# Two convolutions with quantization and batch norm: the pass between them reordered

**Profile.** How to read it: one execution, slowest core, us unless ns; L and a number is a source line. 1 busy time by engine, 2 the same in 40 slices (tenths; PEclk the granted TensorE clock), 3 DMA queues, 4 the chain that set the end, 5 groups by cost and what they waited for, 6 DMA issues and landing times.

```text
span 607.3 us, 10605 instructions; the slowest of 8 cores (603.3 to 607.3 us)
## 1 busy us (share of the span) xinstructions
PE 390.5 (64%) x4240; PEld 297.6 (49%) x4240; DVE 512.8 (84%) x841; ACT 265.9 (44%) x246; POOL 286.6 (47%) x265
## 2 busy tenths in 40 slices
PE   0000000000499999999999999999999397888600
PEld 0000000000068777888778787787778265566400
DVE  1099998767979999999999999999999868677392
ACT  0000000000047566576665666756655267566363
POOL 4000000000069999999999999999998200000000
PEclk9999999999999999999999999999999799999865
DMA  8999999999505999999999993000000399999998
GB/s 236 328 341 342 340 340 344 340 345 330 190 1 183 314 313 319 313 340 322 319 335 295 334 314 125 1 2 1 1 2 2 130 299 328 339 335 337 336 358 310
DMA packets 18192, 153.13 MB, mean 252 GB/s; under 512 B 2144, under 2 KB 3296, under 8 KB 7136
## 3 DMA queue, kind: packets, MB, share of 16 engines
q1 hardware_dynamic: 17280, 151.08, 74.4%
q10 hardware_dynamic: 864, 1.39, 0.9%
HBM read 117.14 MB, written 35.32 MB: 251 GB/s over the span
## 4 chain that ended last, share of the span: by engine, by line
PE 57%; DMA 21%; DVE 14%; ACT 3%; issue 2%; POOL 0%; ACTq 0%; DVEq 0%
PE psum L467 22%; PE psum L420 15%; DMA ring<-x 11%; DVE ring L622 9%; PE psum L418 8%; PE psum L490 7%; DMA ring<-y_spill 6%; DMA ring<-gamma_rows 4%; PE psum L449 4%; ACT ring L559 2%; PE psum L455 2%; ACT q L550 1%; DVE ring L659 1%; DVE ring L709 0%; PE psum L399 0%
## 5 line engine op out<-in xcount | busy, mean ns | idle before, releaser
L377 POOL TENSOR_TENSOR ring<-ring 128x392 f32<-128x392 f32 (+1 forms) x128 | 188.8, 1475 | 25.5 <-ACT ring L536 16.3
L523 ACT ACTIVATE q<-ring,numbers 128x1680 uint16<-128x1680 f32 (+1 forms) x62 | 105.5, 1702 | 120.1 <-DVE numbers L666 120.1
L467 PE MATMUL psum<-q,w_t 128*128 128x196 f16 x1520 | 155.0, 250 | 0.0
L536 ACT COPY ring<-psum 128x588 f32<-128x588 f32 (+1 forms) x128 | 92.9, 726 | 116.9 <-PE psum L455 68.8
L358 POOL TENSOR_TENSOR ring<-q 128x420 f16<-128x420 f16 (+1 forms) x65 | 59.8, 920 | 162.6 <-DVE q L689 162.6
L467 PEld LDWEIGHTS psum<-q,w_t 128*128 128x128 f16 x1520 | 134.2, 96 | 0.1
L709 DVE BATCH_NORM_STATS2 ring<-ring 128x6 f32<-128x392 f32 x256 | 131.2, 552 | 0.0
L702 DVE CUSTOM_DVE_ANT_0 ring<-psum,ring 128x784 f32<-128x784 f32 x128 | 122.5, 957 | 4.8 <-POOL ring L377 2.9
L622 DVE TENSOR_REDUCE ring<-ring 128x1 f32<-128x3136 f32 x29 | 97.8, 3413 | 15.2 <-DMA ring<-x 15.2
L420 PE MATMUL psum<-u,w_t 128*128 128x392 f16 x256 | 87.0, 340 | 2.2 <-DVE u L678 2.2
L490 PE MATMUL psum<-q,w_t 128*32 128x392 f16 x1536 | 75.5, 351 | 18.9 <-issue 11.4
(11 more groups left out here) (90 smaller groups left out, 303.3 us busy)
## 6 DMA issues: line engine op xcount, KB each, us to landing
ring<-x SPq DMA_DIRECT2D x47, 1568.0 KB, 32.2
y_spill<-ring SPq DMA_DIRECT2D x18, 1568.0 KB, 14.6
ring<-y_spill SPq DMA_DIRECT2D x18, 1568.0 KB, 24.6
out<-ring SPq DMA_DIRECT2D x14, 392.0 KB, 7.9
ring<-x SPq DMA_DIRECT2D x12, 392.0 KB, 24.3
ring<-x_own SPq DMA_DIRECT2D x3, 1568.0 KB, 41.0
ring<-w ACTq DMA_DIRECT2D x2, 576.0 KB, 21.7
ring<-x_own SPq DMA_DIRECT2D x1, 980.0 KB, 37.9
```

The lines of the kernel that those rows point to most:

```text
L377: nc.gpsimd.tensor_tensor(here[:, 0:2 * rows].rearrange("p (r k) n -> p r k n", k=2), here[:, 2:4].rearrange("p (r k) n -> p r k n", r=1). ...
L467: mm = pe.matmul(bank, w1_t[:, ODD_ROW * row + 5 * k + weight, :], rows(c, row + 2 * k)[:, :, AT_COL[at_col]:AT_COL[at_col] + W2], start=( ...
L523: nc.scalar.activation(pixels(p, lo, hi), pixels_in(p, lo, hi), ACT.Identity, bias=v("raised"), scale=v("x_steps")).then_inc(q_ready, 1)
L536: nc.scalar.copy(shared[:, g % 2, 2:2 + parts], shared_psum[:, g % 2, 0:parts]).then_inc(shared_out, 1)
```

**Starting point.**

| what | value |
|---|---|
| median of 3 runs | 608.21 us (607.73 to 608.7) |
| profiled execution, and its span on the slowest core | 609.21 us, 607.3 us |
| VectorE, TensorE, ScalarE, GpSimd busy | 84%, 64%, 44%, 47% |
| reloads of stored images | 18 of 1568 KB, 24.6 us from issue to landing (median) |
| first part of x for the last pass (`x_early`), `same_channel` | 588 KB, 76 KB |
| last matmuls of the first convolution issued | near 474 us |
| last two combines start | 473.17 and 475.02 us |
| idle time of VectorE ahead of the combine at 473.17 | 0.48 us, ended by GpSimd |
| scale and bias of the second convolution's input ready | 483.4 us |
| last store issued | 597.7 us |

**Reference program.**

```python
def _quant_ste(x, bits):              # 8 bits
    n = float(2 ** (bits - 1) - 1)
    s = jnp.max(jnp.abs(x)) + 1e-12   # one range for the whole tensor
    return jnp.round(x / s * n) / n * s

def _qconv(x, w):                     # 3x3, padding 1
    return conv(_quant_ste(x, 8), _quant_ste(w, 8))

def _bn(x, gamma, beta):              # mean and variance over images and pixels
    mean = jnp.mean(x, axis=(0, 2, 3), keepdims=True)
    var = jnp.var(x, axis=(0, 2, 3), keepdims=True)
    return (x - mean) * jax.lax.rsqrt(var + EPS) * gamma + beta

# x: 32 images x 128 channels x 56 x 56, float32
identity = x
out = jax.nn.relu(_bn(_qconv(x, w1), gamma1, beta1))
out = _bn(_qconv(out, w2), gamma2, beta2)
return jax.nn.relu(out + identity)
```

**Patch.** The statistics of the first 31 images are merged into one triple (count, mean, variance times count) while the last image is still being convolved; at the end one aggregate takes this triple and the eight sets of the last image. For the last two chunks the statistics of the chunk before come ahead of the combine. The first shift is computed while TensorE does the fold for the range. SyncE issues `same_channel` after the last shared matmuls, `x_early` after the last own matmuls, and the first reload in two parts: the 2,996 floats of each partition that were work space for buffers read up to the last combine, then, after the aggregate, the other 140. The first slot that is given back is reloaded in two halves, each after one engine has read its half.

```diff
--- before.py
+++ after.py
@@ -83,14 +83,14 @@
 
 
     slot = [slot_b(place_at(r)) for r in range(SLOTS)] + [SLOTS]
-    count = [loads_b(B - 1 - (slot_b(B - 1) - j) % SLOTS) for j in range(SLOTS)] + [1]
-    y2_slot, x_slot, after, loads, x_after = [], [], {}, {SLOTS: 1}, []
+    count = [loads_b(B - 1 - (slot_b(B - 1) - j) % SLOTS) for j in range(SLOTS)] + [2]
+    y2_slot, x_slot, after, loads, x_after = [], [], {}, {SLOTS: 2}, []
     for r in range(B):
         j = slot[r]
         if r % YB == 2:
             y2_slot.append(j)
         elif len(slot) < B:
-            count[j] += 1
+            count[j] += 2 if len(slot) == SLOTS + 1 else 1
             after[len(slot)], loads[len(slot)] = r, count[j]
             slot.append(j)
         elif len(x_slot) < YPARTS:
@@ -148,8 +148,12 @@
 
         v12 = small(PAIRS // 2 * W2 + W2, F16).rearrange("p (h r b) -> p h r b", h=2, b=W2)
         v12_odd = small((CP + 1) * W2, F16).rearrange("p (f r b) -> p f r b", f=2, b=W2)
-        stats = small(2 * CH * 2 * 6).rearrange("p (m c s) -> p m c s", m=2, s=6)
-        x_max = small(B - TAILS + TAILS * TAIL)
+        KEPT = used[0]
+        sets = small(2 * CH * 2 * 6 + B - TAILS + TAILS * TAIL)
+        stats = sets[:, 0:2 * CH * 2 * 6].rearrange("p (m c s) -> p m c s", m=2, s=6)
+        x_max = sets[:, 2 * CH * 2 * 6:]
+        others = sets[:, 2 * CH * 2 * 6:2 * CH * 2 * 6 + 3]
+        last_sets = sets[:, CH * 2 * 6:2 * CH * 2 * 6 + 3]
 
         early = ring[:, SLOTS - 1, :]
         w_raw = early[:, 0:9 * P].rearrange("p (t o) -> p t o", t=9)
@@ -323,13 +327,22 @@
             next_x(B - SLOTS - 1)
             sp.wait_ge(shared_done, B * CH)
             sp.dma_start(ident, diagonal).then_inc(ident_loaded, 16)
+            sp.dma_start(same_place, same_channel).then_inc(par_loaded[2], 16)
+            sp.wait_ge(own_done, B * CH)
+            sp.dma_start(x_early, x_own[:, 0:XE * N2]).then_inc(early_loaded, 16)
+            sp.wait_ge(combined, B * CH)
+            sp.dma_start(ring[:, SLOTS, 0:KEPT], y1_d[:, place_at(SLOTS), 0:KEPT]).then_inc(x_loaded[SLOTS], 16)
             sp.wait_ge(aggregated, B)
-            sp.dma_start(ring[:, SLOTS, :], y1_d[:, place_at(SLOTS), :]).then_inc(x_loaded[SLOTS], 16)
-            sp.dma_start(x_early, x_own[:, 0:XE * N2]).then_inc(early_loaded, 16)
-            sp.dma_start(same_place, same_channel).then_inc(par_loaded[2], 16)
+            sp.dma_start(ring[:, SLOTS, KEPT:HW], y1_d[:, place_at(SLOTS), KEPT:HW]).then_inc(x_loaded[SLOTS], 16)
 
             for r in range(SLOTS + 1, B):
                 j = SLOT_C[r]
+                if r == SLOTS + 1:
+                    sp.wait_ge(odd_rows_read, AFTER_C[r] + 1)
+                    sp.dma_start(ring[:, j, HW // 2:HW], y1_d[:, place_at(r), HW // 2:HW]).then_inc(x_loaded[j], 16)
+                    sp.wait_ge(even_rows_read, AFTER_C[r] + 1)
+                    sp.dma_start(ring[:, j, 0:HW // 2], y1_d[:, place_at(r), 0:HW // 2]).then_inc(x_loaded[j], 16)
+                    continue
                 sp.wait_ge(even_rows_read, AFTER_C[r] + 1)
                 sp.wait_ge(odd_rows_read, AFTER_C[r] + 1)
                 sp.dma_start(ring[:, j, :], y1_d[:, place_at(r), :]).then_inc(x_loaded[j], 16)
@@ -577,9 +590,10 @@
             nc.vector.memset(v("raised"), RAISED)
             nc.vector.memset(part2[:], 1.0)
             link(nc.vector.memset(triples[:], 1.0))
-            def max_of_all(k, whole, part):
+            def max_of_all(k, whole, part, meanwhile=lambda: None):
                 dve.wait_ge(ident_loaded, 16 * (1 + k // 3))
                 nc.vector.tensor_scalar(spots, ident, part, None, ALU.mult).then_inc(spots_ready, 1)
+                meanwhile()
                 dve.wait_ge(folded, k + 1)
                 link(nc.vector.tensor_reduce(whole, psum[:, SPARE, 0:P], AX.X, ALU.max))
 
@@ -709,6 +723,13 @@
                     op = nc.vector.bn_stats(stats[:, p % 2, 2 * c + e, :], y1_chunk(g)[:, 2 * e:2 * e + 2, :])
                 op.then_inc(counted, 1)
 
+            def aggregate_others():
+
+                dve.wait_ge(aggregated, B - 1)
+                nc.vector.memset(others[:, 0:1], float((B - 1) * HW))
+                link(nc.vector.bn_aggr(others[:, 1:3], triples[:, 0:B - 1, :].rearrange("p b s -> p (b s)")))
+                link_later(nc.vector.tensor_scalar(others[:, 2:3], others[:, 2:3], float((B - 1) * HW), None, ALU.mult))
+
             def aggregate(p):
                 dve.wait_ge(counted, (p + 1) * CH)
                 nc.vector.bn_aggr(triples[:, p, 1:3],
@@ -740,11 +761,17 @@
             round_first(2)
             for g in range(B * CH):
                 p, c = divmod(g, CH)
-                combine(g)
-                if g > 0:
+                if g >= B * CH - 2:
                     count(g - 1)
+                    combine(g)
+                else:
+                    combine(g)
+                    if g > 0:
+                        count(g - 1)
                 if c == 1 and p > 0:
                     aggregate(p - 1)
+                    if p == B - 1:
+                        aggregate_others()
                 if c % 2 == 1 and p + 1 < B:
                     add_half(p + 1, c // 2)
 
@@ -752,14 +779,14 @@
                     dve.wait_ge(step, links[0])
                     link_later(unit_steps(0, v("gamma1_abs"), v("x_range"))[p - UNITS]())
             count(B * CH - 1)
-            aggregate(B - 1)
+            dve.wait_ge(counted, B * CH)
+            dve.wait_ge(step, links[0])
+            nc.vector.bn_aggr(total[:], last_sets).then_inc(aggregated, 1)
             dve.wait_ge(aggregated, B)
-            link(nc.vector.bn_aggr(total[:], triples[:].rearrange("p b s -> p (b s)")))
             scale_of(0, total[:, 0:1], total[:, 1:2])
 
-            link_later(shift_of(0, pars[:, 1:2]))
             link(nc.vector.tensor_scalar(v("z_part"), v("above"), v("scale1"), pars[:, 1:2], ALU.mult, ALU.add))
-            max_of_all(3, v("z_range"), v("z_part"))
+            max_of_all(3, v("z_range"), v("z_part"), lambda: link_later(shift_of(0, pars[:, 1:2])))
             link(nc.vector.tensor_scalar(v("z_range"), v("z_range"), 0.0, TINY, ALU.max, ALU.add))
             link(nc.vector.reciprocal(v("z_unit"), v("z_range")))
             link(nc.vector.tensor_scalar(v("z_scale"), v("scale1"), v("z_unit"), LEVELS, ALU.mult, ALU.mult))
```

**Outcome.** About level: a run takes 0.2% less time than it did.

The kernel after takes 606.32 us (median of 11 runs), the one before 607.79 us in the same comparison. The ratio is 0.998, 95% interval 0.997 to 0.9989: about 1.2 us by the ratio, 1.5 us by the medians. The profiled execution took 606.95 us, its slowest core spans 605.2 us. Some executions fall into a slower state, in which the cores of one die show a lower clock and the time is 20 to 45 us longer; they are left out of every comparison here.

What follows compares the result with a forecast made beforehand. The prediction took the stretch after the statistics to be bound by DMA; 0.75 us from the halves plus 0.2 us from the statistics gave about 1.0 us, so 607.2 us, range 606.0 to 608.4.

Steps and rivals of the forecast that it cites:

- The bound by DMA, passed on in full: After the statistics: queues full at 339 GB/s, so the sum of about 1.0 us reaches last image, second statistics and stores.
- the halved slot: First reload waiting for a freed slot: VectorE's share of image 0 ends about 0.75 us ahead of ScalarE's, gaining 0.75 us.
- The term without a price: Loads ahead of the first freed slot: 588 KB and 96% of the first reload go out earlier; no gain of their own in the sum.
- nearly gapless: DMA before the change: 2.23 MB take 6.6 us and end near 487, when the next reload's data can begin.
- The tie of the two: Before the change: transfers ahead end near 487, just when data of the reload issued at 485.27 can begin, about 1.8 us after issue.
- The chain of statistics: Between the convolutions: merged aggregates and the shift moved aside shorten the chain hardly, put at 0.2 us.
- The other side: Late last statistics (over 1 us) and a split reload costing more than it gives: kernel 609.0 us; slower given 0.06.

**Why the prediction was right, and where its terms were off.**

**The main cause.** From the reload of the first freed slot (the one whose image 0 has been read) to the last store the DMA queue is hardly ever empty, and the kernel ends when all bytes have gone. The change issues 2.29 MB of loads sooner: the first part of x and `same_channel` around the last matmul, and most of the first reload after the last combine, where all waited for the statistics before. These early loads take bytes out of the full stretch into one in which nothing was transferred. Put into the kernel before by themselves, they made the kernel 1.0 us faster (0.9984, 0.9973 to 0.9994); left out of the change, they left no gain that shows (1.0001, 0.9992 to 1.0011).

The bytes say the same. From 2 us before the end of the last matmul of the first convolution to 32 us after it, the mean of the 8 cores moved 8.69 MB, against 8.26 MB before. That is 0.43 MB or 1.3 us at 339 GB/s, the rate from there on (before it, from 14 to 32 us, the mean is some 315), and the kernel got 1.2 us faster (ratio 0.998). The count, from one execution of each kernel, comes within 0.35 us of the measured time for all variants that were run, and within 0.3 us if it is taken at 60 us. It describes the gain; which edit makes it is shown by the variants.

| kernel | MB after 32 us | difference at 339 GB/s | measured (ratio of 607 us) |
|---|---|---|---|
| before | 8.26 | | |
| after | 8.69 | -1.27 us | -1.21 us |
| after, old statistics chain | 8.58 | -0.94 | -0.85 |
| after, first freed slot reloaded whole | 8.52 | -0.77 | -0.85 |
| before, with the early loads alone | 8.48 | -0.65 | -0.97 |
| after, without the early loads | 8.26 | 0.00 | +0.06 |
| after, whole slot, issued 1.68 us later | 7.98 | +0.83 | +0.49 |
| before, 588 KB moved behind the reloads | 7.84 | +1.24 | +1.03 |

**The bound by DMA, passed on in full: right.** The forecast was that a gain at the start of the reloads reaches the end undiminished. From the last matmul, the last image's read came 1.66 us sooner and the last instruction 1.66 us sooner. Holding the first freed slot's reload back by 1.68 us moved the last image's read by 1.68 us, and the last instruction and the kernel's time by 1.4 and 1.3 us.

The Trainium skill, HBM Reference, section "Specifications (TRN2)", states that the two cores of a pair share their memory's bandwidth, about 358 GB/s each. The trace agrees in kind: with all cores loading, a core whose DMA share is 1.00 moves 338 GB/s, somewhat under that figure. In the kernel after, core 7 ended the first convolution over 2 us ahead of every other core, each by its own trace, and moved 401 to 464 GB/s from 482 to 485 us at shares of 0.98 to 1.16. No run here left a core's partner idle on purpose.

**The size: forecast 1.0 us, measured 1.2 by the ratio.** The kernel took 606.3 us against a forecast of 607.2, in comparisons where the kernel before took 607.8 and, when the forecast was made, 608.2. The chances gave "within 0.2%" more than "faster by over 0.2%"; the gain came out just at that line. That the sum came so near is in part luck: two terms were mis-sized in opposite directions, the early loads at nothing and the halved slot too high.

**The term without a price: the early loads.** The forecast called DMA "nearly gapless" before the change, with the queue running empty near 487 us just as the next reload's data could begin, about 1.8 us after its issue. So it took the early loads only as what lets the freed slot start sooner. Nearly gapless holds: between the transfers ahead and the next data the mean core's queue was empty for 0.4 us. The tie of the two doesn't. In the kernel with the early loads alone, where the queue is empty at the issue, the first data came 0.92 us after it on four cores, 12.1 us after the last matmul. The transfers ahead of the freed slot (2,232 KB of 1,024 bytes are 2.29 MB and 6.7 us at 339 GB/s, not 2.23 and 6.6) landed between 11.9 and 14.4 us, and at 13.8 on core 7, which the forecast had read. On five of the 8 cores the next data followed within 0.1 us: the queue was the gate there, and only the early loads open it. With them alone the first data came 12.8 us after the last matmul on the mean core, instead of 13.5, at an unchanged issue.

How the gain divides is less sure than that it needs the early loads. The mean of the 8 cores' spans, over all executions compared, moved by 0.6 us with the early loads alone. With the shorter chain added, or the halves with the old chain, it moved by 1.15 us (standard error of each 0.2). So on the mean core either of them gives about another 0.6 us once the loads are early, where on the slowest core the loads alone gave 1.0 us and either pair 0.85. The full change was not run beside them.

**The halved slot: forecast 0.75 us, measured between 0.2 and 0.6.** The first freed slot is reloaded in two halves, each as soon as one engine has read its half. VectorE did finish image 0 sooner, by 0.70 us, and the first half was issued that much sooner. Its first data came 0.54 us sooner on the mean core, and by 13 us after the last matmul the halves had moved 0.12 MB more, 0.35 us. In the trace they brought the last image's read 0.17 us and the last instruction 0.57 us forward, and by the table above they are worth 0.5 us. With the slot reloaded whole the kernel stood at 0.9986 (0.9976 to 0.9995) of the one before, which can't be told from the full change.

**The chain of statistics: forecast 0.2 us, measured 0.32 us.** Image 0 was first read 9.01 us after the last matmul instead of 9.33, 0.14 from the merged statistics and 0.18 from the shift moved aside. The aggregate of the 31 others took 0.57 us, where 0.9 was forecast. As forecast, the last combine got later, by 1.28 us, since counts and the aggregate of 31 images stand ahead of it; nothing waited for it that mattered. With the old chain back the kernel stood at 0.9986 (0.9975 to 0.9997) too, so this is not the main gain; like that of the halves, its value can't be told from nothing by the times of the slowest core.

**The other side.** The forecast feared 1 us from statistics that come too late, and it didn't come. A real risk lay elsewhere. In the kernel without the early loads, the signal for the loads came with the merged aggregate, 4.67 us after the last matmul instead of 4.19, and the loads landed 1.3 us later than before. How much of the difference to that kernel is due to this was not run apart.

**What to carry to other kernels.**

Where a queue stays full from some point to the end, price a change by how many bytes have been moved when that stretch begins, counting all that has to go until the last store, and look for stretches ahead of it where nothing is transferred. A start has two gates, the issue and the transfers still queued; work out both on every core, not only on the one in the profile. Here an issue 1.0 us sooner behind a full queue gained nothing, while emptying the queue gained 1.0 us at an unchanged issue. Don't push loads behind a critical one if the stores at the end have to wait for the same queue: 588 KB moved back brought the last image 0.9 us sooner and the kernel 1.0 us later.

**What the runs showed of the hardware.**

Behind an empty queue the cores did not start alike. Of each neighbouring pair (0 and 1, 2 and 3, and so on) exactly one had its first data 0.91 to 0.96 us after the start of the issuing instruction, in six of the eight kernels (all but the one before and the one after without its early loads, where the queue was still full on most cores). The other followed after 1.0 to 2.5 us, on some cores because earlier transfers were still under way. With the early loads added alone no core had any left, and there it took 2.3 to 2.5 us on all four. Which core of a pair came first changed from kernel to kernel. No run tests why. The Trainium skill, DMA: Bandwidth & Descriptors, section "Specifications", gives about 0.6 us to the first byte on this path, which fits the core that comes first if it is counted from the end of the issuing instruction (0.33 us long).

The full rate came later than the first data: the mean of the 8 cores passed 350 GB/s only some 2.2 us after a whole reload was issued and 2.9 us after a first half.

A DMA share of 1.00 didn't mean one rate: on core 6 of the kernel after it went with 267 GB/s from 486 to 488 us and with 411 from 490 to 492, and with 340 GB/s from 510 to 550.
